# Turns of the unit matrix in TensorE's waits, a feed-forward with more buffers, and a mixture whose third shared round comes before the experts

### Which function is being tuned?

```python
x = x + attention_0(layernorm(x), ctx_1024)
x = x + ffn_0(layernorm(x))          # h*gamma+beta, 128 -> 512, Silu, 512 -> 128; residual + 0.5*z
x = x + attention_1(layernorm(x), ctx_1024)
x = x + ffn_1(layernorm(x))
def ffn_1(x):                         # T = 2048 tokens, E = 8 experts, top 2, capacity 320
    logits = rmsnorm(xf) @ router_w.T
    ...
    dispatch = order[:, :capacity]    # tokens of each expert, in order
    xg = xf[dispatch]
    eout = jnp.einsum('eci,eih->ech', silu(xg @ rg) * (xg @ ru), rd)   # inner width 512
    contrib = eout * (w * valid)[..., None]
    routed = jnp.zeros_like(xf).at[dispatch.reshape(-1)].add(contrib.reshape(-1, h))
    shared = silu(x @ sg) * (x @ su) @ sd                               # inner width 1024
    return shared + routed
```

### Which lines change?

A helper issues transposes of the unit matrix into a PSUM bank that nothing reads at that time. They stand in front of waits at the end of the feed-forward, at both ends of the second attention and at the head of the mixture. The feed-forward has two buffers where it had one, another order of its steps, and a Silu on one column at its head. In the mixture three shared rounds stand ahead of the experts and one behind. Each scattered row carries three more columns (token number, first choice, difference of logits); a slot's weight is worked out after the reload, each expert has its own tiles of 128 slots, and only the first pair of experts is transposed ahead of the expert rounds. ScalarE weighs an expert's rows as it evicts them, and GpSimd adds them to `out` in DRAM by indirect DMA, where `m.x` has been stored before; the last shared round is added to `out` in the same way.

```diff
+def idle_turns(pe, bank, ident, count):
+
+
+    for _ in range(count):
+        pe.transpose(bank[:, 0:128], ident[:], ident[:])
...
-        hT = sb("f_hT", [P, 2, N], F32R)
-        y = sb("f_y", [P, FT, N])
+        hT = sb("f_hT", [P, 2, 2, N], F32R)
+        y = sb("f_y", [P, 2, FT, N])
         z = sb("f_z", [P, CH, D])
         b2h = sb("f_b2h", [P, D])
-        psH = ctx.enter_context(nc.psum_tensor("psH", [P, N], F32))
+        psH = ctx.enter_context(nc.psum_tensor("psH", [P, 2, N], F32))
         psY = ctx.enter_context(nc.psum_tensor("psY", [P, FT, N], F32))
-        psZ = ctx.enter_context(nc.psum_tensor("psZ", [P, N], F32))
+        psZ = ctx.enter_context(nc.psum_tensor("psZ", [P, 2, N], F32))
...
                 def down(c):
-                    at_least(pe, z_read, c)
+                    at_least(pe, z_read, c - 1)
                     pe.wait_ge(y_ready, (c + 1) * FT)
                     for t in range(CH):
                         for f in range(FT):
-                            last = pe.matmul(psZ[:, t * P:(t + 1) * P], y[:, f, t * P:(t + 1) * P], m.w2f[:, f, :],
+                            last = pe.matmul(psZ[:, c % 2, t * P:(t + 1) * P], y[:, c % 2, f, t * P:(t + 1) * P], m.w2f[:, f, :],
                                              start=f == 0, stop=f == FT - 1)
                     last.then_inc(z_full, 1)
 
 
                 transpose_in(0)
+                transpose_in(1)
                 up(0)
-                transpose_in(1)
                 up(1)
+                transpose_in(2)
                 for c in range(CHUNKS - 2):
-                    transpose_in(c + 2)
                     down(c)
                     up(c + 2)
+                    if c == 0:
+                        transpose_in(3)
                 down(CHUNKS - 2)
                 down(CHUNKS - 1)
+                idle_turns(pe, psY[:, 0, :], m.ident, 16)
...
+                act.activation(y[:, 0, 0, 0:1], m.cols[:, 0:1], ACT.Silu)
                 scale_h(0)
                 scale_h(1)
-                for c in range(CHUNKS - 2):
+                silu(0)
+                for c in range(1, CHUNKS - 1):
                     silu(c)
-                    scale_h(c + 2)
-                silu(CHUNKS - 2)
+                    scale_h(c + 1)
                 silu(CHUNKS - 1)
...
                 layer_norms(0)
+                layer_norms(1)
                 split_h(0)
-                layer_norms(1)
+                split_h(1)
                 late.moments(EARLY, B)
                 late.finish()
-                split_h(1)
                 layer_norms(2)
                 late.turn_to_second()
                 late.second_step()
@@ -1090,8 +1101,8 @@
                 late.second_step()
                 late.second_step()
                 layer_norms(3)
+                split_h(3)
                 residual(0)
-                split_h(3)
                 residual(1)
...
+                idle_turns(pe, psO, m.ident, 6)
                 transpose_inputs(0, 0)
+                idle_turns(pe, psO, m.ident, 5)
                 project_q(1, 0)
+                idle_turns(pe, psO, m.ident, 10)
                 project_q(2, 1)
+                idle_turns(pe, psO, m.ident, 10)
                 transpose_inputs(3, 1)
                 pe.wait_ge(misc_done, 3)
                 pe.wait_ge(keys_in[0][0], 80)
                 for u in range(AHEAD):
                     scores(u, 0, 0, u)
+                idle_turns(pe, psO, m.ident, 14)
...
+                idle_turns(pe, psO, m.ident, 8)
                 transpose_attended(end, "at'", B, 1)
                 project_out(end, "wo'")
+                idle_turns(pe, psO, m.ident, 10)
...
-        SH_ROUNDS = B * P // N // 4
+        SH_ROUNDS = B * P // N // 2
         EX_ROUNDS = E // 2
+        EARLY_ROUNDS = SH_ROUNDS - 1
+        LATE = 4 * EARLY_ROUNDS
...
-        def sections(engine, body, before_experts=None):
-            for i in range(SH_ROUNDS):
+                    self.tile0 = i * (2 * FS) + late * (EX_ROUNDS * 2 * FE)
+                    self.job0 = i * 2 + late * (EX_ROUNDS * 2)
+
+                self.item0 = i * 2
+
+        def sections(engine, body, before_experts):
+            for i in range(EARLY_ROUNDS):
                 body(Section("shared", i))
-            if before_experts:
-                before_experts()
-            body(Section("expert", 0))
-            with engine.Fori(1, EX_ROUNDS - 1) as i:
-                body(Section("expert", i))
-            body(Section("expert", EX_ROUNDS - 1, last=True))
-            for i in range(SH_ROUNDS):
-                body(Section("shared", i, 1, last=i == SH_ROUNDS - 1))
+            before_experts()
+            for i in range(EX_ROUNDS):
+                body(Section("expert", i, last=i == EX_ROUNDS - 1))
+            body(Section("shared", EARLY_ROUNDS, last=True))
...
+                sp.dma_start(out[LATE:B].rearrange("b s d -> s b d"), m.x[:, LATE:B, :]).then_inc(stored, 16)
+                for g in range(EARLY_ROUNDS - 1):
+                    sp.wait_ge(shared_read, 2 * g + 2)
+                    sp.dma_start(out[4 * g:4 * g + 4].rearrange("b s d -> s b d"), m.x[:, 4 * g:4 * g + 4, :]).then_inc(stored, 16)
                 sp.wait_ge(scattered, 16 * 2 * B)
-                sp.dma_start(xg[:], m.gathered.rearrange("(t p) d -> p t d", p=P)).then_inc(xg_loaded, 16)
+                sp.wait_ge(consts, 5)
+                slots = m.gathered.rearrange("(e t p) d -> p e t d", e=E, p=P)
+                for c, (at, rows) in enumerate(SLOT_TILES):
+                    sp.dma_start(xg[0:rows, :, c, :], slots[0:rows, :, c, :]).then_inc(xg_loaded, 16)
+                g = EARLY_ROUNDS - 1
+                sp.wait_ge(shared_read, 2 * g + 2)
+                sp.dma_start(out[4 * g:4 * g + 4].rearrange("b s d -> s b d"), m.x[:, 4 * g:4 * g + 4, :]).then_inc(stored, 16)
...
+                pool.wait_ge(weights_ready, 1)
+                pool.wait_ge(stored, 64)
+                for e in range(E):
+                    pool.wait_ge(expert_read, e + 1)
+                    at_least(pool, added, 16 * len(SLOT_TILES) * e)
+                    for c, (at, rows) in enumerate(SLOT_TILES):
+                        pool.indirect_dma_start(out_rows, bass.IndirectOffsetOnAxis(ap=token[0:rows, e, c:c + 1], axis=0),
+                                                eo[0:rows, e % 2, c, :], None, bounds_check=B * P - 1, oob_is_err=False,
+                                                compute_op=ALU.add).then_inc(added, 16)
+
+                pool.wait_ge(added, 16 * len(SLOT_TILES) * E)
                 for b in range(2):
-                    pool.wait_ge(eo_stored[b], 32 * EX_ROUNDS)
-                for t in range(B):
-                    for c in range(TOP):
-                        pool.indirect_dma_start(picked[:, c, t, :], None, m.expert_out,
-                                                bass.IndirectOffsetOnAxis(ap=slot[:, c, t:t + 1], axis=0)).then_inc(picked_in[t // 4], 16)
+                    pool.wait_ge(late_ready, b + 1)
+                    t = LATE + 2 * b
+                    pool.dma_start(out[t:t + 2].rearrange("b s d -> s b d"), late_part[:, 2 * b:2 * b + 2, :], accum_op=ALU.add).then_inc(late_added, 16)
...
                     n = X_UT + f
+                    idle_turns(pe, psD[:, 0, :], m.ident, (12, 5, 3, 12)[f])
                     at_least(pe, x_done, n - 1)
                     pe.wait_ge(u_ready, f + 1)
                     for t in range(4):
-                        last = pe.transpose(psX[:, n % 2, t * P:(t + 1) * P], u[:, 4 * f + t, :], m.ident[:])
+                        last = pe.transpose(psX[:, n % 2, t * P:(t + 1) * P], u[:, 4 * f + t, 0:D], m.ident[:])
                     last.then_inc(x_full, 1)
+                idle_turns(pe, psD[:, 0, :], m.ident, 8)
                 pe.wait_ge(x_done, X_LOGITS)
                 for t in range(B):
...
+                            pe.wait_ge(x_done, sec.item0 + (X_XGT + b + 1))
+                        if sec.kind == "expert" and b == 1 and not sec.last:
+                            transpose_pair(sec.i + 1)
...
-                        at_least(pe, down_read, sec.job0 + (b - 1))
+                        if sec.kind == "expert":
+                            if isinstance(sec.i, int) and sec.i == 0:
+                                pe.wait_ge(shared_read, EARLY_ROUNDS * 2 + (b - 1))
+                            else:
+                                pe.wait_ge(expert_read, sec.i * 2 + (b - 1))
+                        elif sec.last:
+                            pe.wait_ge(expert_read, E + (b - 1))
+                        else:
+                            at_least(pe, shared_read, sec.i * 2 + (b - 1))
...
-                        n = X_XGT + f
+                    pe.wait_ge(xg_loaded, 16 * ST)
+                    transpose_pair(0)
+
+                def transpose_pair(i):
+                    for b in range(2):
+                        n = i * 2 + (X_XGT + b)
```

(124 more changed lines are left out.)

70 lines of the change are left out of this document (30 added, 40 removed).

### What does the profiler show before the change?

How to read it: one execution, slowest core, us unless ns; L and a number is a source line. 1 busy time by engine, 2 the same in 40 slices (tenths; PEclk the granted TensorE clock), 3 DMA queues, 4 the chain that set the end, 5 groups by cost and what they waited for, 6 DMA issues and landing times. The chain is left out here.

```text
span 784.9 us, 15752 instructions
## 1 busy us (share of the span) xinstructions
PE 660.7 (84%) x5534; PEld 550.3 (70%) x5534; DVE 489.1 (62%) x1333; ACT 348.4 (44%) x975; POOL 270.5 (34%) x280
## 2 busy tenths in 40 slices
PE   5698899999999999997688488999847882999975
PEld 5586778788887878775567356666536881888865
DVE  5679775775767575769576468777677331343353
ACT  2456366565646565655033145556411231443320
POOL 3055466343323333333000263443300771000572
PEclk8999999999999999998679579999956995899998
DMA  9110200000000000000176033443110102241154
GB/s 288 48 62 2 75 2 8 0 7 0 0 7 0 7 0 0 0 1 1 60 197 166 15 80 86 96 94 90 36 55 0 35 17 72 79 116 51 47 76 50
DMA packets 52587, 39.72 MB, mean 51 GB/s; under 512 B 4709, under 2 KB 46699, under 8 KB 52542
## 3 DMA queue, kind: packets, MB, share of 16 engines
q1 hardware_dynamic: 47278, 29.65, 13.7%
q0 software_dynamic: 4688, 8.24, 5.6%
q10 hardware_dynamic: 576, 1.25, 0.4%
HBM read 18.63 MB, written 5.77 MB: 31 GB/s over the span
## 5 line engine op out<-in xcount | busy, mean ns | idle before, releaser
L380 POOL TENSOR_TENSOR probs<-probs,rec 128x1024 f32<-128x1024 f32 x64 | 121.3, 1896 | 219.7 <-DVE rec L821 219.7
L466 ACT ACTIVATE probs<-psS,nmx 128x256 f32<-128x256 f32 x256 | 118.2, 482 | 3.1 <-DVE nmx L812 3.1
L2167 DVE TENSOR_TENSOR m_a<-m_s,m_psU 128x256 f32<-128x256 f32 (+1 forms) x96 | 42.2, 442 | 66.7 <-ACT m_s L1980 66.6
L1980 ACT ACTIVATE m_s<-m_psG 128x256 f32<-128x256 f32 (+1 forms) x96 | 38.6, 402 | 94.4 <-PE m_psU L1892 94.4
L812 DVE TENSOR_REDUCE nmx<-psS 128x4 f32<-128x1024 f32 x64 | 77.6, 1214 | 1.1 <-PE psS L602 1.1
L602 PE MATMUL psS<-k,q 64*128 64x256 f32 x512 | 72.9, 404 | 3.4 <-ACT probs L466 3.4
L613 PE MATMUL psT<-ident,probs 128*128 128x128 f32 x512 | 70.2, 282 | 2.9 <-POOL probs L380 2.9
L613 PEld LDWEIGHTS psT<-ident,probs 128*128 128x128 f32 x512 | 60.2, 146 | 4.8 <-POOL probs L380 4.6
L476 ACT COPY probs<-psT 128x512 f32<-128x512 f32 x64 | 37.5, 586 | 58.7 <-PE psT L613 56.0
L629 PE MATMUL psM<-probs,v 128*64 128x128 f32 x512 | 54.9, 291 | 8.4 <-DVE probs L817 6.5
L1884 POOL DMA_INDIRECT k1T<-expert_out,m_slot x32 | 30.7, 958 | 89.5 <-DMA expert_out<-m_eo 80.0
(11 more groups left out here) (272 smaller groups left out, 1684.9 us busy)
## 6 DMA issues: line engine op xcount, KB each, us to landing
s_kc<-k1T SPq DMA_DIRECT2D x16, 256.0 KB
s_k_blocks<-k1T SPq DMA_DIRECT2D x64, 48.0 KB
s_q_blocks<-s_q1T POOLq DMA_DIRECT2D x64, 48.0 KB, 2.2
sgu_raw<-in_L_ffn_rg SPq DMA_DIRECT2D x8, 256.0 KB, 3.5
sgu_raw<-in_L_ffn_ru SPq DMA_DIRECT2D x8, 256.0 KB, 4.3
rd<-in_L_ffn_rd SPq DMA_DIRECT2D x8, 256.0 KB, 4.9
s_k_blocks<-zeros SPq DMA_DIRECT2D x1, 2048.0 KB, 13.2
s_q_blocks<-zeros SPq DMA_DIRECT2D x1, 2048.0 KB, 9.9
```

Of the source, the lines that this page charges most:

```text
L380: pool.tensor_tensor(part, part, rec[:, unit % 2, :].rearrange("p (h k) -> p h k", k=1).to_broadcast([P, 4, 256]), ALU.mult).then_inc(prob ...
L466: last = act.activation(pr[:, slot, r, i, :], psS[:, unit, r, 256 * i:256 * i + 256], ACT.Exp, bias=nmx[:, unit, h:h + 1], accum_out=total ...
L1980: act.activation(s[:, k % 2, 0:n], psG[:, k % 2, 0:n], ACT.Silu).then_inc(s_ready, 1)
L2167: dve.tensor_tensor(dst, s[:, k % 2, 0:n], psU[:, k % 2, 0:n], ALU.mult).then_inc(a_ready, 1)
```

### How long did it take before?

| what | value |
|---|---|
| median of 3 runs | 780.92 us (780.27 to 782.05) |
| the profiled execution's own time / its span | 786.68 us / 784.9 us |
| PE, PEld busy | 660.7 us (84%), 550.3 us (70%) |
| DVE, ACT, POOL busy | 489.1, 348.4, 270.5 us |
| mean granted TensorE clock | 0.919 |
| POOL `gathered<-m_u,m_slot` (L1878), 32 indirect DMA issues | 31.5 us, mean 986 ns |
| POOL `k1T<-expert_out,m_slot` (L1884), 32 indirect DMA issues | 30.7 us, mean 958 ns |

### What was predicted before the run?

TensorE work was taken to bound the mixture except around the dispatch. Gains of about 15 us (mixture), 5 (feed-forward) and 4 plus 4 (turns) made about 28 us, giving 752 us, between 739 and 768 in 8 cases of 10.

### What happened to the run time?

The edit saved 4.2% of the run time.

The kernel after takes 748.49 us (median of 4 runs, 746.57 to 749.32) against 780.68 us before (780.27 to 782.05): a ratio of 0.9581, 95% interval 0.9559 to 0.9604, or 32.2 us less. The profiled execution after took 749.32 us over a span of 747.6 us, at a mean granted TensorE clock of 0.959 (0.919 before). The spans differ by 37.3 us and the medians by 32.2, because the profiled execution of before was one of its slower ones (786.68 us).

A forecast was written before the change was run, and what follows sets the result against it.

The forecast's parts named there:

- the main mechanism: Mixture: a third shared round ahead of the experts overlaps the scatter, shrinking a hole of some 21 us to about 4.
- The mixture's term: Mixture: third round moved ahead, gathers replaced by adds; net gain about 15 us, including some 4 of the end's waits.
- The wait ahead of the first expert pair: Mixture, before the experts: the hole of some 21 us was to shrink to about 4 for the first transposes.
- The expert rounds: Mixture, expert sections: taking in the other pairs' transposes, they were to go from 59.6 us to perhaps 65.
- the gain at the end, apart from the round that moved: End of the mixture: some 4 us of waits on gathers were to go, counted within the net 15 us.
- The feed-forward, forecast at 5 us: Feed-forward: second bank, earlier Silu table and doubled y were to take about 5 us out.
- The turns of the unit matrix, forecast at 8 us: Idle transposes ahead of waits: 4 us gained at the second attention's head and 4 at the router.
- At the head of the second attention the step that failed: Head of the second attention: turns were to gain 4 us where TensorE work went at about half speed.
- At the router the step that failed: Router, at the mixture's head: turns were to gain 4 us where TensorE work went at about half speed.
- The way in which it could have ended slower: Expert adds: 14 us per expert instead of about 6 would hold ScalarE, then TensorE, ending near 787 us; slower 0.05.

### Why was the prediction right in its total, and where its steps missed?

Forecast were 752 us, between 739 and 768, and a gain of about 28 us; measured were 748.49 us and 32.2. The sign, the range and the main mechanism held. But the terms for the mixture and for the feed-forward were too small and those for the turns of the unit matrix too large, so the closeness of the total is partly luck.

**The main cause is the mixture.** With the mixture of the kernel before put back (without the turns at its head), all else as after, the kernel took 771.42 us (ratio 0.9845): 20.6 of the 32 us. The largest part of it is the place of the third shared round. Before, TensorE had used up two shared rounds while the token rows were still being scattered, and was busy 5.1 of 21.4 us until the experts began. After, a round of 21.8 us fills that stretch and only one is left at the end. With two rounds ahead and two behind again, and the new adds kept, the kernel took 764.5 us, 14.1 us more, and TensorE waited 12.5 us for the reload in one piece.

**The mixture's term, forecast at 15 us, measured 20.6 by that run and about 23 by the traces.** The path was right and three sizes were not. The wait ahead of the first expert pair was put at 4 us; from the end of the third round to the first expert product it is 1.5 us. The expert rounds were put at 65 us; from that product to the first one of the last shared round they take 62.8 us (59.6 before). And the gain at the end, apart from the round that moved, was put at 4 us: the rest fell by 29.3 us, which is one round of about 22 and some 7 for the waits on gathered rows, the combination and the tail.

**The feed-forward, forecast at 5 us, is worth 8 to 11.** Its stage fell from 47.5 to 36.0 us, and with the old feed-forward put back the kernel took 758.49 us, 8.4 us more by the ratio and 10.0 by the medians. The term was mis-sized; in the traces two things make it up. TensorE's idle time in the stage fell from 13.0 to 6.1 us: before, it stopped for 2.96 us behind the first twelve products, for a Silu that stood behind the scaling of the second chunk and a table load of 1.28 us, and on Silu again for 0.93, 0.93 and 2.67 us; after, the largest of its waits between the first product and the last is 1.6 us. And its busy time fell from 34.4 to 29.9 us: before, its products took 0.63 us each, at half speed, until about 405 us, on both sides of that stop; after, it works from 389.6 to 397.5 without a stop, and its products take 0.40 us from about 393. One wait shows how much hangs on the second buffer: with Silu again waiting until the chunk before had left `y`, everything else as after, the kernel took 764.93 us, 16.3 us more, because scaling of the next chunk stands behind that Silu in ScalarE's order.

**The turns of the unit matrix, forecast at 8 us (4 at the second attention's head, 4 at the router), are worth about 3.** Without any of them the kernel took 752.65 us (749.44 to 755.75), 2.9 us more with about 4 us either way, so zero isn't ruled out. At the head of the second attention the step that failed took a low clock for lost time. The turns raised the granted clock there from 0.59 to 0.94, and the stage went from 29.4 us without them to 26.7. One link of its chain, six products and their copies, went only from 3.74 to 3.07 us, since ScalarE's and VectorE's copies in it took the same 1.02 us (two) and 0.88 us (two) in both. Against the kernel before, with 28.1 us, the stage gained only 1.4 us: in the kernel after and in that without turns the first transposes come 4.8 us behind the feed-forward's last product, and before they came 3.9 us behind it.

At the router the step that failed took it as certain that turns give a full clock. There the logits, 32 small products one behind the other, are TensorE's own work. In the profiled execution after they ran at 0.50 and took 6.9 us, as before. With the same turns they ran at 0.9 to 1.00 in three other profiled executions, of kernels changed elsewhere (two rounds ahead, four buffers for the experts' rows, one wait of the feed-forward), and took 3.6 to 4.0 us. From the router's transpose to the first scatter these three took 33.6 to 34.1 us, the kernel after 36.9 and the kernel before 36.5. So about 3 of the 4 us are to be had there, but only in some executions.

**The way in which it could have ended slower didn't come true.** It was that the adds of one expert wait for those of the one before and hold ScalarE, and through it TensorE; an expert's adds were put at about 6 us if harmless and at 14 if harmful. Measured, they follow those of the expert before by 7.1 to 9.5 us: three issues, each about 1.9 us from the one before, and a landing of 2.5 to 5 us. Eight of them run from 671 to about 734 us, beside the expert rounds and the last shared round, and ScalarE waits 2.8, 3.6 and 2.2 us on them. Little of that reached the end: with four buffers for the rows these waits were gone, and from the first eviction of expert rows to the end the kernel took 76.6 us for 78.2; the whole took 748.08 us, which can't be told from the kernel after.

In the chain of the kernel after, such a link of an expert's adds looks like this (start, length, what):

```profile
679.44 0.33 POOL out L1910
679.77 1.53 issue
681.29 1.55 POOL out L1910
682.85 0.30 issue
683.15 4.95 DMA out<-m_eo,m_token
688.21 0.49 issue
```

The chain follows the adds from 671 to 718.5 us because ScalarE's eviction is released by them. With four buffers the chain runs through TensorE's products instead and, from the first eviction on, the time is only 1.6 us shorter: TensorE's own work is nearly as long as the adds.

That the expert adds stand in a row at all has a reason which the Trainium skill states, page "DMA: Bandwidth & Descriptors", section "Rules for kernel authors": an accumulating DMA reads its destination and writes it later, and a write of the same bytes that lands in between is lost, so one waits for the earlier DMA's semaphore. A token has two experts, so two experts' adds can name the same row. No run here took that wait away.

### What carries over to other kernels?

When an engine idles for a transfer, look first for independent work of about the wait's length that now stands at the end: moving a round of 22 us into a hole of 21 was worth 14 us here, while filling the waits with idle turns gave about 3, which isn't told from zero. A low granted clock in a stretch is a gain to be had only for the part of the stretch that TensorE's own work ends; where copies by other engines stand between the products, ask how long they take first. And buffers and order are one change: an order that puts ScalarE's work for the next chunk behind an operation that waits on a full buffer is worse than the old order, by 6 us here by the medians and 8 by the ratios.

### What did the runs show of the hardware that was not expected?

- An indirect DMA that adds rows to DRAM holds GpSimd 1.55 us for 128 rows of 512 bytes, where an indirect scatter of 128 rows takes 0.98 us; three of them and their landing took 7.1 to 9.5 us. Page of the kernel after, costliest groups (busy us, mean ns, idle before):

```profile
L1910 POOL DMA_INDIRECT out<-m_eo,m_token x24 | 38.3, 1594 | 56.4 <-ACT m_eo L2050 33.9
...
L1901 POOL DMA_INDIRECT gathered<-m_u,m_slot x32 | 31.5, 985 | 44.5 <-issue 44.5
```

- The same turns gave different clocks in different executions. Of five profiled executions with the same turns ahead of the logits, two ran the logits at 0.50 (the kernel after and that with the old feed-forward) and three at 0.9 to 1.00. Just before, TensorE did the same in all five: it waited 2.13 us, did four transposes at full speed and then eight turns. In the two the clock fell within these eight turns. What decides it, no run here shows. The eight turns and the first logit of the kernel after, then of the one with two rounds ahead of the experts:

```profile
569.67 1.33 PE L39 MATMUL m_psD<-ident 128*128 128x128 f32 x8
571.24 0.38 PE L1942 MATMUL m_psX<-m_rwT,m_uT 128*128 128x16 f32 x1 [0.24 <-DVE m_uT L2073]
```

```profile
574.16 1.04 PE L39 MATMUL m_psD<-ident 128*128 128x128 f32 x8
575.73 0.28 PE L1943 MATMUL m_psX<-m_rwT,m_uT 128*128 128x16 f32 x1 [0.53 <-DVE m_uT L2076]
```
